# A fifth state of the lead stage's products on GpSimd, and its queues laid out anew

## The chip, the cores and the metric

One Trainium2 chip, 8 of its cores. Every core runs the same program on its own half of a sequence (4 sequences of 1024 rows, 512 rows to a core) and on the 512 rows before it, the lead. The metric is the time of one execution on the device, in microseconds (us), of the slowest core.

## The reference, cut to what matters

```python
# first block, on a layer-normed x
x_dbl = einsum('bld,ed->ble', x, W_xproj)            # 64 dt, 16 B, 16 C
delta = softplus(einsum('blr,dr->bld', dlt, W_dt) + b_dt)
A = -exp(A_log)                                       # 512 channels x 16 states
h = exp(delta * A) * h + delta * B * u                # scan over the sequence
y = sum over states of h * C  (+ x * D)
x = x + y
# second block
x = x + bitlinear(gelu(bitlinear(layernorm(x), w_fc)), w_proj)   # ternary weights
```

The state h at the start of a core's half is needed before its own scan can run. It is a sum over the lead rows: for each of 16 states n and 4 blocks a of 128 channels, the sum over t of exp(A * sum of later deltas) * delta * u * B.

## The kernel before

Channels lie on partitions (4 blocks of 128), time along the free dimension (512 columns). After a head that makes delta, u and the running sums `dsum` of the lead comes **the lead stage**: 64 steps (n, a). In each ScalarE makes the decay `exp(dsum * A)` (line 690, into a ring of 8 buffers), another engine makes delta*u*B, and VectorE multiplies the two and sums along the row in one instruction (line 1348), whose sum is the state at the start, `hst`.

The product delta*u*B comes in two ways. **By TensorE** (48 steps, `by_diagonal`, line 981): four fp32 matrix products of 128 columns of the transposed delta*u (`dut`) with diagonal matrices of B (`lead_dg`, one state's four made by one GpSimd instruction, line 519), into one of three PSUM banks in turn, which is free again when the step that read it is done. **By GpSimd** (16 steps, `direct`, line 533): one product of delta*u (`work_lead`) with a row of B spread over all partitions, into one of four `pp` buffers; it waits for the step four direct ones back. Since VectorE then has two SBUF operands, ScalarE writes that step's decay into the fourth PSUM bank, `da_direct` (`decay_direct`, line 698). There is one such bank: the decay of a direct step waits for the direct step before it to be done, and all later work of ScalarE queues behind it.

Every engine's queue holds the 64 steps in the same order, and between them the preparation of the core's own half, placed by hand at the step numbers in `AT`, `DIAG_AT` and `POOL_STEPS`: transposes and projections (`own_ut`, `own_dc`, `make_bt`, `make_z` on TensorE), their evacuations and the softplus parts (`evac_ut`, `evac_dc`, `evac_bt`, `abs_z`, `exp_z`, `log_z` on ScalarE), `one_plus`, `positive`, `add_ln` on VectorE, `correction` and `du` on GpSimd, and the ternary weights: `magnitudes` (ScalarE k = 1 to 3, VectorE both halves of k = 0), `gamma`, four roundings (line 341) and four clippings `sign` (line 351) on VectorE. An item placed at step i stands in its engine's queue before that step's work on ScalarE, VectorE and GpSimd, behind it on TensorE.

**After the steps** ScalarE makes `bs(0)` (four instructions, line 710) and then, in turns with the first decays of the own half, the four of `bs(1)`. TensorE makes own fills 0 to 3 (transposes of `bs(0)`, line 989), eight products of the skip path (line 999), fills 4 to 6 (of `bs(1)`) and then the first `gather` (line 1012) of what GpSimd multiplied from the first two scans (VectorE, line 1372; GpSimd, line 572). SyncE issues every DMA in order; ahead of the lead stage it stores the B rows of the direct states to DRAM, reads a piece of the weights and spreads the B rows over all partitions (lines 439 to 445).

Of the kernel before, what the change touches and what calls it, by code (L numbers as in the profile page):

```python
# [12 lines left out]
P = 128  # L13
# [13 lines left out]
def build(nc, x_own, x_lead, wx_t, wdt_t, b_dt, a_log, d_param, w_pieces, out):  # L27
    CH, D = x_own.shape
# [4 lines left out]
    ND = D // P  # L33
    NT = CH // P
# [6 lines left out]
    LEAD, OWN = 0, 1  # L41
# [14 lines left out]

    N_DIRECT = 4
    DIRECT = list(range(NS - N_DIRECT, NS))  # L60
    LEAD_DIAG = list(range(NS - N_DIRECT))
    BY_PE = [(n, a) for half in (0, 2) for n in (0, 1) for a in (half, half + 1)]
    BY_PE += [(n, a) for n in LEAD_DIAG[2:] for a in range(ND)]
    BY_POOL = [(n, a) for n in DIRECT for a in range(ND)]
    POOL_STEPS = [5, 8, 9, 11, 13, 15, 16, 18, 21, 24, 32, 37, 44, 50, 55, 62]
    lead_steps = []
    made = [0, 0]
    for i in range(STEPS):
        pool_turn = i in POOL_STEPS
        lead_steps.append(((BY_POOL if pool_turn else BY_PE)[made[pool_turn]], pool_turn, made[pool_turn]))  # L70
# [15 lines left out]
    for j, count, engine in [(0, 2, 'pool'), (2, 2, 'pool'), (4, 2, 'pool'), (6, 1, 'pool'), (7, 1, 'dve'),  # L86
# [5 lines left out]
    BS = 3  # L92
# [18 lines left out]
    OWN_BY_DVE = ('ln',)  # L111

    AT = dict(
        pe_lead_dut=3, warm_delta=28, warm_dut1=10, warm_dut2=0, warm_dut3=10,
        pe_ut0=3, pe_ut1=5, pe_ut2=6, pe_ut3=9, pe_dc0=7, pe_dc1=9, pe_dc2=13, pe_dc3=13, pe_bt=17, pe_z0=19, pe_z1=20,
        pe_z2=23, pe_z3=26, pe_gamma=19, pe_dut0=54, pe_dut1=54, dve_r0=25, dve_z0=30, dve_r1=28, dve_z1=41,
        dve_gamma=22, abs0=7, abs0b=16, abs1=0, abs2=8, skip_dg=31, act_lead_dut0=0, act_lead_dut1=0, act_lead_dut2=4,
        act_lead_dut3=5, act_ut0=8, act_ut1=11, act_dc=16, act_bt=18, act_z0=23, act_e0=24, act_z1=28, act_e1=28,
        act_ln=34, act_dut0=61, act_dut1=63, abs3=9, round0=24, round1=40, round2=42, round3=53, sign0=28, sign1=45,
        sign2=52, sign3=60, corr0=38, corr1=41, du0=42, du1=51, ln0=34, ln1=48,  # L120
    )

    x_own_t = x_own.rearrange("(t p) d -> p t d", p=P)
# [2 lines left out]
    c_dram = nc.dram_tensor("c_dram", (NS, CH), F32).ap()  # L126
    b_dram = nc.dram_tensor("b_dram", (N_DIRECT, CH), F32).ap()

    SKIP_FROM, SKIP_FIRST = 12, 2
    DIAG_AT = [None, None, 1, 1, 2, 14, 15, 36, 37, 41, 46, 56]  # L130

    with ExitStack() as ctx:
        def sb(name, shape, dt=F32):
# [5 lines left out]
        def sem(name):  # L139
            return ctx.enter_context(nc.semaphore(name))  # L140
# [3 lines left out]
        skip_dg = sb("skip_dg", [P, ND, P])  # L144
# [23 lines left out]
        work = [work_lead[:, :], xl[:, :, :].rearrange("p t d -> p (t d)")]  # L168
# [10 lines left out]
        hh = sb("hh", [P, 4, CH])  # L179
        pp = sb("pp", [P, 4, CH])  # L180
# [12 lines left out]
        cb = sb("cb", [P, CG, NS // CG * CH])  # L193
        bs = sb("bs", [P, BS, NT * D])

        lead_dg = bs[:, :, :].rearrange("p m f -> p (m f)").rearrange("p (j t q) -> p j t q", j=len(LEAD_DIAG), t=NT)
        spare = sb("spare", [P, F])


        raw = [cb[:, k, :] for k in range(CG)]  # L200
        raw += [work_lead[:, :], dsum[:, :, :].rearrange("p a t -> p (a t)")[:, 0:F], work[OWN], spare[:, :]]
        b_wide = hh

        y = ps("y", [P, NT, 512])
        dbu = ps("dbu", [P, 2, 512])
# [45 lines left out]
        b_wide_in = sem("b_wide_in")  # L251
# [15 lines left out]
        fill_done = sem("fill_done")  # L267
        direct_done = sem("direct_done")
# [153 lines left out]
        with nc.Block() as block:  # L422
            @block.sync
            def _(sp):
# [10 lines left out]
                for k in range(2):  # L435
                    sp.dma_start(raw[k], w_pieces[k]).then_inc(raw_in[k], 16)

                sp.wait_ge(dc_ready, 1)
                sp.dma_start(b_dram, dc[ONE - N_DIRECT:ONE, :]).then_inc(b_stored, 16)
                sp.dma_start(raw[2], w_pieces[2]).then_inc(raw_in[2], 16)  # L440
                sp.wait_ge(b_stored, 16)
                sp.dma_start(b_wide[:, :, :].rearrange("p n t -> p (n t)"),
                             b_dram.rearrange("n t -> (n t)").partition_broadcast(P)).then_inc(b_wide_in, 16)
                for k in range(3, CG):
                    sp.dma_start(raw[k], w_pieces[k]).then_inc(raw_in[k], 16)

# [22 lines left out]
            def _(pool):  # L469
# [51 lines left out]

                def direct(k, n, a):
                    if k == 0:
                        pool.wait_ge(b_wide_in, 16)
                    if k < ND:
                        pool.wait_ge(du_ready, a + 1)
                    if k >= 4:

                        pool.wait_ge(step_done, step_of_direct[k - 4] + 1)
                    else:  # L530

                        pool.wait_ge(delta_ready, ND)
                    nc.gpsimd.tensor_tensor(pp[:, k % 4], work[LEAD][:, a * CH:(a + 1) * CH], b_wide[:, n - DIRECT[0]],  # L533
                                            ALU.mult).then_inc(direct_done, 1)

                rstd(len(STAT_PARTS) - 1)
# [76 lines left out]
            def _(act):  # L613
# [86 lines left out]
                def scale_b(m, t):  # L700

                    n = OWN_SCALED[m]
                    if t == 0:
                        if m < BS:

                            act.wait_ge(fill_done, (m + 1) * ND * NT)
                        else:
                            act.wait_ge(fill_done, fill_of_own[OWN_SCALED[m - BS] * ND + ND - 1] + 1)
                    act.wait_ge(dut_ready, ND + t // 2 + 1)
                    nc.scalar.activation(bs[:, m % BS, t * D:(t + 1) * D], dut[:, OWN, t], ACT.Copy,  # L710
                                         scale=bt[:, OWN, t, n:n + 1]).then_inc(bs_ready, 1)
# [76 lines left out]
                for s in range(STEPS):  # L788
                    n, a = divmod(s, ND)
# [744 lines left out]
```

## Time and profile before

| | us |
|---|---|
| median of 3 runs | 245.29 (245.28 to 245.39) |
| the profiled execution | 245.27 |
| its span on the slowest core (core 0) | 243.5 |
| spans of all cores | 242.2 to 243.5 |
| busy: TensorE, VectorE, ScalarE, GpSimd | 222.7, 206.9, 194.1, 146.9 |

The profiled execution lies 1.8 us above its span and 0.02 us below the median. All engines work for most of the span, but not in the same stages, so the stages have to be read one by one: the lead stage runs from 33.8 to 95.1 us of the span. The busy time of a pipelined engine holds overlaps, so starts of neighbouring instructions say more than durations.

### The profile page before, as it was taken

The numbers are of one execution on the slowest core, as the hardware profiler recorded it, in microseconds if no ns is written. First come the engines' busy times: TensorE is split into PE (matmuls) and PEld (weight loads), VectorE is DVE, ScalarE is ACT, GpSimd is POOL, SyncE is SP. The second block draws the span as 40 slices with busy tenths as digits, with TensorE's granted clock in tenths as the row PEclk, the third lists the DMA queues.
The fourth block names the chain that finished last, engine by engine and source line by source line (L and its number), as shares of the span: only waits on it lengthen the run. The fifth ranks groups of instructions, "written<-read, shape, count | busy, mean of one in ns | idle before, by whom it ended". The sixth has DMA issues, their size and how long they took to land.

```text
span 243.5 us, 4552 instructions; the slowest of 8 cores (242.2 to 243.5 us)
## 1 busy us (share of the span) xinstructions
PE 222.7 (91%) x1610; PEld 180.5 (74%) x1610; DVE 206.9 (85%) x352; ACT 194.1 (80%) x333; POOL 146.9 (60%) x133
## 2 busy tenths in 40 slices
PE   5879889899887998899999998978899999999995
PEld 5847787678886998899988997966764445555574
DVE  2468997799999999999999999999965899899431
ACT  2338999999996699999999999995559778965420
POOL 3022689995583595999999999997576000031010
PEclk9999999999999999999999999999999999999999
DMA  6998900001206438950000000000000000001111
GB/s 125 258 324 253 288 23 4 1 5 61 114 1 207 140 109 249 285 223 0 3 3 0 3 0 0 3 0 0 3 1 4 0 0 0 3 0 43 43 45 45
DMA packets 4672, 17.47 MB, mean 72 GB/s; under 512 B 1237, under 2 KB 1493, under 8 KB 2986
## 3 DMA queue, kind: packets, MB, share of 16 engines
q1 hardware_dynamic: 4650, 17.18, 23.0%
q8 instruction: 13, 0.21, 0.3%
q14 instruction: 9, 0.07, 0.1%
HBM read 16.09 MB, written 1.09 MB: 71 GB/s over the span
## 4 chain that ended last, share of the span: by engine, by line
PE 49%; POOL 5%; DVE 5%; issue 1%; DVEq 0%; POOLq 0%
PE y L1108 11%; PE aux L1156 10%; PE y L1012 9%; PE aux L981 4%; PE dbu L981 4%; POOL pp L572 3%; PE aux L989 3%; DVE hh L1372 3%; PE y L1139 2%; POOL ut L572 2%; PE dbu L989 2%; PE dbu L1156 1%; PE dbu L329 1%; DVE ut L1372 1%; PE y L999 1%
## 5 line engine op out<-in xcount | busy, mean ns | idle before, releaser
L572 POOL TENSOR_TENSOR pp<-hh,cb 128x1024 f32<-128x1024 f32 (+2 forms) x24 | 50.7, 2128 | 5.9 <-DVE hh L1372 3.8
L690 ACT ACTIVATE w<-delta,neg_a 128x512 f32<-128x512 f32 x64 | 43.2, 707 | 0.4 <-DVE hh L1372 0.4
L981 PE MATMUL dbu<-bs,dut 128*128 128x128 f32 x256 | 32.4, 277 | 2.6 <-DVE w L1348 2.1
L981 PEld LDWEIGHTS dbu<-bs,dut 128*128 128x128 f32 x256 | 30.5, 192 | 4.9 <-issue 3.3
L690 ACT ACTIVATE w<-dsum,neg_a 128x512 f32<-128x512 f32 x48 | 31.4, 710 | 0.0
L710 ACT ACTIVATE bs<-dut,bt 128x512 f32<-128x512 f32 x44 | 30.9, 708 | 0.0
L1108 PE MATMUL y<-w,delta 128*128 128x512 f16 x128 | 28.9, 379 | 0.8 <-DVE delta L1431 0.8
L1012 PE MATMUL y<-ident,pp 128*128 128x128 f32 x172 | 26.7, 277 | 2.6 <-POOL pp L572 2.5
L1372 DVE TENSOR_TENSOR_SCAN hh<-w,hst,aux 128x512 f32<-128x512 f32 (+1 forms) x26 | 28.5, 1135 | 0.0
L1156 PE MATMUL aux<-w,cb 128*128 128x512 f16 (+1 forms) x128 | 26.8, 352 | 0.0
L1372 DVE TENSOR_TENSOR_SCAN hh<-w,hst,dbu 128x512 f32<-128x512 f32 (+1 forms) x22 | 24.7, 1163 | 0.3
L572 POOL TENSOR_TENSOR ut<-ut,cb 128x1024 f32<-128x1024 f32 (+1 forms) x11 | 23.9, 2175 | 1.1 <-DVE ut L1372 1.1
L602 POOL TENSOR_SCALAR tiny<-tiny 128x1 f32<-128x1 f32 x4 | 0.8, 190 | 39.0 <-ACT bs L832 39.0
L1012 PEld LDWEIGHTS y<-ident,pp 128*128 128x128 f32 x172 | 19.5, 141 | 5.1 <-POOL pp L572 3.9
L1108 PEld LDWEIGHTS y<-w,delta 128*128 128x128 f16 x128 | 12.4, 98 | 14.3 <-issue 1.0
L1348 DVE SCALAR_TENSOR_TENSOR w<-w,dbu 128x512 f32<-128x512 f32 x32 | 21.1, 679 | 1.1 <-PE dbu L981 1.1
L533 POOL TENSOR_TENSOR pp<-work_lead,hh 128x512 f32<-128x512 f32 x16 | 20.7, 1331 | 0.0
L1156 PEld LDWEIGHTS aux<-w,cb 128*128 128x128 f16 x128 | 12.4, 98 | 9.2 <-issue 0.2
L981 PE MATMUL aux<-bs,dut 128*128 128x128 f32 x128 | 17.3, 278 | 2.0 <-DVE w L1348 2.0
L981 PEld LDWEIGHTS aux<-bs,dut 128*128 128x128 f32 x128 | 15.6, 192 | 3.3 <-issue 3.3
L519 POOL TENSOR_TENSOR bs<-ident,bt 128x512 f32<-128x512 f32 x12 | 14.5, 1233 | 4.1 <-ACT bt L648 4.1
L989 PE MATMUL aux<-ident,bs 128*128 128x128 f32 x96 | 15.4, 274 | 1.5 <-DVE w L1348 0.6
(189 smaller groups left out, 504.6 us busy)
## 6 DMA issues: line engine op xcount, KB each, us to landing
cb<-in_w_pieces SPq DMA_DIRECT2D x4, 1024.0 KB, 10.6
cb<-c_dram SPq DMA_DIRECT2D x4, 1024.0 KB, 5.9
xl<-in_x_lead SPq DMA_DIRECT2D x4, 256.0 KB, 4.3
xo<-in_x_own SPq DMA_DIRECT2D x2, 512.0 KB, 9.7
hh<-b_dram SPq DMA_DIRECT2D x1, 1024.0 KB, 8.7
work_lead<-in_w_pieces SPq DMA_DIRECT2D x1, 1024.0 KB, 6.9
dsum<-in_w_pieces SPq DMA_DIRECT2D x1, 1024.0 KB, 10.8
xl<-in_w_pieces SPq DMA_DIRECT2D x1, 1024.0 KB, 13.8
```

Of the source, the lines that this page charges most:

```text
L519: nc.gpsimd.tensor_tensor(lead_dg[:, j] if c == LEAD else dg[j], ident[:, :].unsqueeze(1).to_broadcast([P, NT, P]), bt[:, c, :, n:n + 1].t ...
L533: nc.gpsimd.tensor_tensor(pp[:, k % 4], work[LEAD][:, a * CH:(a + 1) * CH], b_wide[:, n - DIRECT[0]], ALU.mult).then_inc(direct_done, 1)
L572: nc.gpsimd.tensor_tensor(out, state, rows, ALU.mult).then_inc(prod_pool, 1)
L690: nc.scalar.activation(da[:, g % DA], source, ACT.Exp, scale=neg_a[:, a, n:n + 1]).then_inc(exp_ready, 1)
L710: nc.scalar.activation(bs[:, m % BS, t * D:(t + 1) * D], dut[:, OWN, t], ACT.Copy, scale=bt[:, OWN, t, n:n + 1]).then_inc(bs_ready, 1)
L981: i = nc.tensor.matmul(fill[bank_of(f)][:, t * P:(t + 1) * P], dut[:, c, t, a * P:(a + 1) * P], lead_dg[:, j, t] if c == LEAD else dg[j][: ...
L989: i = nc.tensor.transpose(fill[bank_of(f)][:, t * P:(t + 1) * P], bs[:, m % BS, t * D + a * P:t * D + (a + 1) * P], ident[:, :])
L1012: i = nc.tensor.matmul(y[:, t, a * P:(a + 1) * P], pp_of(r)[:, t * P:(t + 1) * P], ident[:, :], is_transpose=True, start=False, stop=(s == ...
L1108: m = nc.tensor.matmul(zb[:, k], part[:, i, a * P:(a + 1) * P], w1[:, a, k * 512:(k + 1) * 512], start=(v == 0 and a == 0), stop=(v == 1 a ...
L1156: m = nc.tensor.matmul(acc[:, cols], part[:, i % 2, q * P:(q + 1) * P], w2[:, q, cols], start=(k == 0 and v == 0 and a == 0), stop=(k == H ...
L1348: nc.vector.scalar_tensor_tensor(da[:, i % DA], da[:, i % DA], 1.0, fill[bank_of(k)], ALU.mult, ALU.mult, accum_out=hst[:, s:s + 1]).then_ ...
L1372: nc.vector.tensor_tensor_scan(hh_of(r)[:, lo:hi], da[:, (STEPS + s) % DA, lo:hi], fill[bank_of(fill_of_own[r])][:, lo:hi], hst[:, s:s + 1 ...
```

## The change

States 11 to 15 are made by GpSimd instead of 12 to 15: 20 direct steps and 44 by TensorE, with 11 sets of diagonals instead of 12. The fifth state's row of B lies where the twelfth set of diagonals was (the end of `bs`); so the scaling that overwrites that buffer waits for all direct products. The B rows come by two DMAs instead of one (1 MB, and 256 KB). And all placements in the lead stage are other ones. The number of the steps, ScalarE's decays and VectorE's products stay.

```diff
-    N_DIRECT = 4
+    N_DIRECT = 5
-    POOL_STEPS = [5, 8, 9, 11, 13, 15, 16, 18, 21, 24, 32, 37, 44, 50, 55, 62]
+    POOL_STEPS = [4, 6, 9, 12, 14, 17, 19, 20, 22, 24, 28, 35, 36, 39, 45, 49, 52, 55, 57, 61]
     AT = dict(
-        pe_lead_dut=3, warm_delta=28, warm_dut1=10, warm_dut2=0, warm_dut3=10,
-        pe_ut0=3, pe_ut1=5, pe_ut2=6, pe_ut3=9, pe_dc0=7, pe_dc1=9, pe_dc2=13, pe_dc3=13, pe_bt=17, pe_z0=19, pe_z1=20,
-        pe_z2=23, pe_z3=26, pe_gamma=19, pe_dut0=54, pe_dut1=54, dve_r0=25, dve_z0=30, dve_r1=28, dve_z1=41,
-        dve_gamma=22, abs0=7, abs0b=16, abs1=0, abs2=8, skip_dg=31, act_lead_dut0=0, act_lead_dut1=0, act_lead_dut2=4,
-        act_lead_dut3=5, act_ut0=8, act_ut1=11, act_dc=16, act_bt=18, act_z0=23, act_e0=24, act_z1=28, act_e1=28,
-        act_ln=34, act_dut0=61, act_dut1=63, abs3=9, round0=24, round1=40, round2=42, round3=53, sign0=28, sign1=45,
-        sign2=52, sign3=60, corr0=38, corr1=41, du0=42, du1=51, ln0=34, ln1=48,
+        pe_lead_dut=3, warm_delta=37, warm_dut1=24, warm_dut2=6, warm_dut3=3, pe_ut0=4, pe_ut1=4, pe_ut2=5, pe_ut3=6,
+        pe_dc0=7, pe_dc1=12, pe_dc2=12, pe_dc3=12, pe_bt=18, pe_z0=24, pe_z1=24, pe_z2=24, pe_z3=24, pe_gamma=13,
+        pe_dut0=53, pe_dut1=54, dve_r0=24, dve_z0=30, dve_r1=31, dve_z1=39, dve_gamma=20, abs0=9, abs0b=0, abs1=2,
+        abs2=8, skip_dg=12, act_lead_dut0=1, act_lead_dut1=1, act_lead_dut2=5, act_lead_dut3=5, act_ut0=6, act_ut1=9,
+        act_dc=13, act_bt=19, act_z0=23, act_e0=25, act_z1=30, act_e1=30, act_ln=36, act_dut0=57, act_dut1=61, abs3=5,
+        round0=23, round1=43, round2=54, round3=58, sign0=24, sign1=56, sign2=63, sign3=63, corr0=35, corr1=41, du0=43,
+        du1=53, ln0=36, ln1=46,
     )
-    DIAG_AT = [None, None, 1, 1, 2, 14, 15, 36, 37, 41, 46, 56]
+    DIAG_AT = [None, None, 1, 1, 1, 10, 20, 32, 34, 41, 44]
-        b_wide = hh
+        b_wide = [hh[:, k] for k in range(ND)] + [bs[:, BS - 1, D * NT - CH:]]
                 sp.wait_ge(b_stored, 16)
-                sp.dma_start(b_wide[:, :, :].rearrange("p n t -> p (n t)"),
-                             b_dram.rearrange("n t -> (n t)").partition_broadcast(P)).then_inc(b_wide_in, 16)
+                sp.dma_start(hh[:, :, :].rearrange("p n t -> p (n t)"),
+                             b_dram[0:ND, :].rearrange("n t -> (n t)").partition_broadcast(P)).then_inc(b_wide_in, 16)
+                sp.dma_start(b_wide[ND], b_dram[ND, :].partition_broadcast(P)).then_inc(b_wide_in, 16)
                     if k == 0:
-                        pool.wait_ge(b_wide_in, 16)
+                        pool.wait_ge(b_wide_in, 2 * 16)
                         if m < BS:
-                            act.wait_ge(fill_done, (m + 1) * ND * NT)
+                            act.wait_ge(fill_done, min((m + 1) * ND * NT, len(BY_PE)))
+                            if m == BS - 1:
+                                act.wait_ge(direct_done, len(BY_POOL))
```

## Rows read from the trace of the kernel before

**Rows 1.** The chain of waits: start, duration (us), engine, tile, line.
```profile
97.79 2.39 POOL pp L572
...
100.31 0.63 PE y L1012 x4
100.94 0.44 PE aux L989 x4
...
101.82 0.89 PE dbu L981 x8
```

**Rows 2.** Busy time by stretch: stretch, length, then PE, PEld, DVE, ACT, POOL.
```profile
33.84:61.92 28.08, 26.22 (x181) 21.45 (x182) 24.31 (x67) 27.07 (x40) 24.45 (x21) 1.00 0.08 30
61.92:95.19 33.27, 29.26 (x243) 27.52 (x242) 32.98 (x83) 29.11 (x46) 23.10 (x15) 1.00 0.37 121
...
100.30:124.70 24.40, 24.39 (x218) 23.92 (x219) 24.40 (x22) 24.40 (x39) 24.40 (x11) 1.00 0.28 93
```

**Rows 3.** Timeline of VectorE: start, duration, idle before and its releaser in brackets.
```profile
33.84 0.66 DVE L1348 SCALAR_TENSOR_TENSOR w<-w,dbu 128x512 f32<-128x512 f32 x1
...
42.92 0.69 DVE L1345 SCALAR_TENSOR_TENSOR pp<-pp,aux 128x512 f32<-128x512 f32 x1 [1.33 <-ACT aux L698]
...
61.32 0.68 DVE L1227 TENSOR_SCALAR dut<-xl 128x1024 f32<-128x1024 f32 x1
61.92 0.68 DVE L1348 SCALAR_TENSOR_TENSOR w<-w,dbu 128x512 f32<-128x512 f32 x1
...
88.09 0.68 DVE L1345 SCALAR_TENSOR_TENSOR pp<-pp,aux 128x512 f32<-128x512 f32 x1
...
95.19 2.45 DVE L1372 TENSOR_TENSOR_SCAN hh<-w,hst,dbu 128x512 f32<-128x512 f32 x2
```

**Rows 4.** Three lines' instructions: ns min/median/max, first and last start.
```profile
L341 DVE TENSOR_SCALAR w<-cb,inv_gam x4: 1276/1280/1699, 55.9 to 85.3; 128x2048 int16<-128x2048 f32 x4
...
L351 DVE TENSOR_SCALAR w<-w x4: 682/894/1232, 60.3 to 91.4; 128x2048 f16<-128x2048 int16 x4
...
L533 POOL TENSOR_TENSOR pp<-work_lead,hh x16: 1274/1310/1777, 36.0 to 87.8; 128x512 f32<-128x512 f32 x16
```

**Rows 5.** Groups of instructions, lead stage: count, busy us, mean ns, idle before.
```profile
L500 POOL TENSOR_TENSOR dut<-xl,dut 128x1024 f32<-128x1024 f32 x2 | 4.7, 2372 | 3.8 <-DVE dut L1227 3.8
...
L1249 DVE TENSOR_TENSOR delta<-delta,xl 128x1024 f32<-128x1024 f32 x2 | 2.4, 1215 | 0.0
L1241 DVE SCALAR_TENSOR_TENSOR delta<-y,dut 128x1024 f32<-128x1024 f32 x2 | 2.4, 1214 | 0.0
```

**Rows 6.** Timeline of ScalarE in the head and the lead stage.
```profile
28.19 1.06 ACT L681 ACTIVATE dut<-y 128x512 f32<-128x512 f32 x2
...
40.31 1.91 ACT L617 ACTIVATE w<-cb 128x2048 f16<-128x2048 f32 x1
...
42.20 0.69 ACT L698 ACTIVATE aux<-dsum,neg_a 128x512 f32<-128x512 f32 x1
...
60.74 2.55 ACT L690 ACTIVATE w<-dsum,neg_a 128x512 f32<-128x512 f32 x4
...
89.44 1.00 ACT L684 ACTIVATE dut<-y 128x1024 f32<-128x1024 f32 x1
...
90.96 2.55 ACT L710 ACTIVATE bs<-dut,bt 128x512 f32<-128x512 f32 x4
```

**Rows 7.** Timeline of TensorE around both ends of the lead stage.
```profile
22.49 3.22 PE L329 MATMUL y<-ident 128*128 128x128 f32 x28
...
34.66 1.13 PE L981 MATMUL dbu<-bs,dut 128*128 128x128 f32 x8 [0.91 <-DVE w L1348]
...
98.47 1.09 PE L989 MATMUL dbu<-ident,bs 128*128 128x128 f32 x8 [0.37 <-ACT bs L710]
```

**Rows 8.** Timeline of the DMA queue (SP): start and length of the issue.
```profile
21.15 0.33 SPq L442 DMA_DIRECT2D hh<-b_dram  x1
```

**Rows 9.** The page's DMA issues: size, median us from issue to landing.
```profile
hh<-b_dram SPq DMA_DIRECT2D x1, 1024.0 KB, 8.7
```

More of the change, by code:

```diff
@@ L194, in build @@
         bs = sb("bs", [P, BS, NT * D])
-        lead_dg = bs[:, :, :].rearrange("p m f -> p (m f)").rearrange("p (j t q) -> p j t q", j=len(LEAD_DIAG), t=NT)
+        lead_dg = bs[:, :, :].rearrange("p m f -> p (m f)").rearrange("p (j t q) -> p j t q", j=BS * ND, t=NT)
         spare = sb("spare", [P, F])
@@ L532, in direct @@
                         pool.wait_ge(delta_ready, ND)
-                    nc.gpsimd.tensor_tensor(pp[:, k % 4], work[LEAD][:, a * CH:(a + 1) * CH], b_wide[:, n - DIRECT[0]],
+                    nc.gpsimd.tensor_tensor(pp[:, k % 4], work[LEAD][:, a * CH:(a + 1) * CH], b_wide[n - DIRECT[0]],
                                             ALU.mult).then_inc(direct_done, 1)
```

## Prediction

> **What bounds the kernel now.** I read the chain of waits first. From 100.3 us on it runs through TensorE without a gap for 24 us, fill after gather, and it enters that run from a product of GpSimd, 97.79 plus 2.39, at the first gather at 100.31 [rows 1]. The busy time by stretch agrees: TensorE is busy 24.39 of 24.40 us there [rows 2]. So whatever the lead stage gains must arrive as an earlier first gather; what reaches it later is a loss of the same size. Next the stretches of the lead stage itself: VectorE has 24.31 busy of 28.08 us and then 32.98 of 33.27 [rows 2], TensorE 29.26 of the latter. So VectorE bounds the lead stage, its idle time there is 3.77 + 0.29 = 4.06 us, and nearly all of it lies in the first 28 us, where ScalarE is busy 27.07 of 28.08. Third, the timelines of VectorE and ScalarE, for what ended the idle time: the longest wait, 1.33, is for a decay which ScalarE could begin only after 1.91 of weight magnitudes [rows 3, 6].
>
> **What the change takes away and adds.** TensorE loses four fills of 0.89 [rows 1], 3.56 us. This is off the path, since TensorE waits for VectorE to free banks, the longest time 0.91 [rows 7]. GpSimd gains four products of 1.31 and loses one set of diagonals: less than 5.2 us more, in queue time that it has (24.45 of 28.08 and 23.10 of 33.27 busy [rows 2, 4]). VectorE and ScalarE keep all 64 steps: a direct step costs them as much as another. So the whole removal is worth nothing by itself; the time hangs on the new order. It is worth at most VectorE's 4.06 of idle time.
>
> **DMA.** The second B load is 256 KB ahead of the fourth weight piece. The first load starts at 21.15 and lands 8.7 later, at 29.9 [rows 8, 9]. A quarter of its time more, 2.2, gives 32.1, and GpSimd's first product stands behind the diagonals and starts at 36.0 [rows 4]; ScalarE reads that weight piece at 36.0 in the new order. Both hidden, with 4 us to spare; without cover it would cost those 2.2.
>
> **The walk, start to step 28.** I go through the new queues with starts of this trace. A VectorE instruction follows the one ahead 0.07 before its end: a step costs 0.60 to 0.61 [rows 3], an instruction of 1024 columns (`positive`, `add_ln`, a magnitude half) 1.14 [rows 5], a rounding 1.21 and a clipping 0.61 at their shortest [rows 4]. A decay costs ScalarE 0.61, as (2.55 - 0.71) / 3, an evacuation of 1024 columns 0.9, a magnitude 1.89 (40.31 to 42.20), and its result is with VectorE 0.72 after its start (42.20 to 42.92) [rows 3, 6].
> ScalarE starts at 28.19 as before. The second transposition of delta*u now stands behind 24 warm-up transposes instead of 10, at 3.22 / 28 = 0.11 each [rows 7], so its evacuation waits 0.9 for it and ends at 30.7. Then, in order: decay 1, magnitude 1 and decays 2, 3 and 4 to 35.0, two evacuations and magnitude 3 to 37.9, decay 5 to 38.5, an evacuation, decays 6 and 7 to 40.6, magnitude 2 to 42.5, decay 8 at 42.51.
> VectorE starts as now at 33.84 [rows 3], first with a magnitude half (moved from step 16). Step 3 waits 0.2 for its fill (the bank comes free after step 0), step 5 starts at 38.8 (wait 0.5), step 6 at 40.1 (0.7), step 8 at 43.25: 1.9 of wait behind magnitude 2. With the other magnitude half and then step 9, step 12 starts at 46.86. From there the waits are short: 0.55 at step 13 (ScalarE's evacuation stands behind three projections of TensorE), 0.2 each at 19 and 22, 0.15 at 20. Steps 19 and 20 are neighbours and both direct: decay 20 starts only when step 19 is done, which would cost 0.8 (0.69 of decay and the wait on both sides against a step of 0.61), but `gamma`'s four small instructions lie between and cover it; the pair 35, 36 is covered likewise by `add_ln` of 1.14. TensorE's four z in a block at step 24 lie beside round0, and ScalarE gets to them just as they end. GpSimd is idle at clipping 0, so that one is short.
> Step 28 then starts at 61.0. Before, it started at 61.92 with the second `one_plus` of 0.60 (61.32 to 61.92) already done [rows 3]: compared like with like 61.6 against 61.9. **The first 28 us are thus 0.3 better, not 4.**
>
> **Step 28 to the end.** From 28 to 55 VectorE has 27 steps (16.5), `one_plus` 0.6, two `positive` and two `add_ln` 4.56, two roundings 2.4 and waits of 0.5 (0.26 at step 30 behind ScalarE's `abs_z` and `exp_z`, 0.22 at step 34 for a bank): step 55 starts at 85.6, against 88.09 before [rows 3]. But clippings 1 to 3 and rounding 3 now come after it, 0.61 x 3 + 1.21 = 3.0, with 9 steps of 5.5: scans begin at 94.1 if nothing collides, at 95.0 if clipping 1 and rounding 3 take their longest (1.23 and 1.70, so 0.55 + 0.42 more [rows 4]), against 95.19 [rows 3]. With 2.4 of two scans and 2.4 of product the gather's operand is there, as before, 5.1 after that: 99.2 to 100.1.
> **ScalarE is what comes last instead.** Its decay 57 waits for the direct step 55 (done at 86.3). Behind it stand decays 58 to 60, the second evacuation of the own half (0.9), decays 61 to 63: 7 x 0.61 + 0.9 = 5.2, so `bs(0)` starts at 91.5, against 90.96 [rows 6]. Before, TensorE's fill 4 came 98.47 - 90.96 = 7.51 after that start, and it had waited 0.37 for ScalarE [rows 6, 7]. The same turns give 99.0 now. Three fills of 0.44 [rows 1] bring the first gather to 100.4, against 100.31. Its operand is there, so nothing else is later.
>
> **Sum.** The profiled execution was 245.27, 1.8 above its span and 0.02 below the median; 245.27 + 0.1 = **245.4**.
>
> **A rule that speaks against it.** Beside GpSimd a clipping took 1.23 instead of 0.68 and a rounding 1.70 instead of 1.28, and a product of GpSimd 1.78 instead of 1.31 [rows 4]. The Trainium skill, SBUF — State Buffer, section "Who interferes with whom", states that VectorE in a two-port mode and GpSimd share a port pair under an exclusive lock, and whoever comes second blocks fully. By that rule GpSimd's five own diagonals, which follow its last product from 85 on, meet clipping 1 and rounding 3, and the scans begin at 95.0 and not at 94.1, which ScalarE's later end hides. The trace agrees in kind, by the long and the short instructions named above; the sum is the same by either.
>
> **Rivals.** *Faster:* VectorE gets to step 55 earlier than I walk. Both of the paths at the end hang on that step, so each microsecond of it is one at the end. For it: the waits of steps 13 to 34 add up to 1.6 in my walk, while in the whole second stretch VectorE waits 0.29 now [rows 2], and TensorE has 3.56 less to do in them. Two thirds of them gone: 245.4 - 1.1 = 244.3; all of them 243.8. Against: most are for ScalarE, whose work is the same. A variant in which TensorE was the bound gives 245.27 - 3.56 = 241.7; VectorE's 0.29 idle speaks against it.
> *Slower, by collisions at the end:* four VectorE instructions in two-port form follow step 55. If GpSimd is late, because its second `du` or its last products slip, its diagonals run beside all four: 3 x 0.55 + 0.42 = 2.07 on 94.1 gives 96.2, the first gather at 101.3, and 246.3. It decides from 1.2 us of collisions on, since up to 95.3 ScalarE hides them.
> *Slower, by the ring at steps 35 and 36:* ScalarE's second `log_z` waits for GpSimd's second correction (2.37 [rows 5]) behind `one_plus`, and decay 36 behind both. In my walk it is ready 0.18 before VectorE wants it. If the correction is late by 1, VectorE and everything behind it is late by 0.8: 246.2. It decides once the correction ends after 67.6.
> *That the change does not do what it says:* I see no such case; 44 fills and 20 products have to show.
>
> **How the numbers follow.** A measurement of this kernel can tell about 0.2%, 0.5 us, from no change. No difference within that (244.9 to 245.8, the forecast's own range) 0.40; faster 0.34, of it 0.02 the TensorE variant; slower 0.26, half for each mechanism. The range takes in all of the faster case's waits and the slower cases with some addition, 243.8 to 246.6.
>
> **What would show it.** Right: VectorE's idle time in its first 28 us about 4 again, the longest wait at step 8 behind a magnitude; step 55 near 85.6; scans from 94.1 to 95.0; `bs(0)` from 91.5; fill 4 waiting for ScalarE for over 1 us; the first gather within 0.4 of 100.3 and waiting for nothing of GpSimd. Wrong: scans behind 95.3 with clippings of 1.2; a first gather before 99.8; a granted clock under 1.00; or a time that moves while the first gather does not, since I let everything behind it shift unchanged.

## The result, and the profile after

The changed kernel takes 247.86 us, median of 4 runs (247.49 to 247.92), against 245.28 for the kernel before on the same chip: ratio 1.0104, 95% interval 1.0092 to 1.0116. It is **2.58 us slower**. The forecast was 245.4, no change, with a range that ended at 246.6. The profiled execution took 247.81, 1.8 above its span, which is the same distance as before.

The spans and granted clocks by core of the changed kernel; before, the clock was 0.999 to 1.000 on all eight:

```profile
core 0: 244.4 us, clock 0.993
...
core 3: 246.0 us, clock 0.986
core 4: 245.7 us, clock 0.986
core 5: 244.0 us, clock 0.993
```

The busy time by stretch of the changed kernel, core 3, for the stretches of [rows 2]; the columns are as there, and the third number from the end is the granted clock (1.00 is 2.4 GHz, 0.50 is 1.2 GHz):

```profile
33.80:61.92 28.12, 25.83 (x184) 21.47 (x183) 24.27 (x69) 27.19 (x42) 24.14 (x21) 1.00 0.12 39
61.92:95.19 33.27, 25.87 (x210) 24.29 (x210) 33.10 (x78) 28.52 (x44) 27.93 (x19) 0.98 0.22 77
...
92.00:96.00 4.00, 3.52 (x20) 2.97 (x20) 4.00 (x13) 4.00 (x7) 1.54 (x2) 0.72 0.51 180
96.00:100.00 4.00, 3.49 (x17) 3.41 (x17) 3.91 (x5) 4.00 (x8) 0.75 (x1) 0.50 0.99 250
```

TensorE is 3.39 us less busy in the second stretch, close to the four fills it lost, and VectorE has still no idle time there (0.17). VectorE's own instructions became longer, as the next view shows. And TensorE's granted clock is down behind 92: 0.72 in the mean from 92 to 96, and 0.50, its lower level, from 96 to 100.

VectorE's timeline (start, duration, idle time ahead in brackets), after; "..." marks lines left out:

```profile
43.25 0.69 DVE L1351 SCALAR_TENSOR_TENSOR w<-w,dbu 128x512 f32<-128x512 f32 x1 [1.81 <-ACT w L691]
...
46.81 0.68 DVE L1348 SCALAR_TENSOR_TENSOR pp<-pp,aux 128x512 f32<-128x512 f32 x1
...
55.21 1.62 DVE L341 TENSOR_SCALAR w<-cb,inv_gam 128x2048 int16<-128x2048 f32 x1
...
57.97 0.68 DVE L1230 TENSOR_SCALAR dut<-xl 128x1024 f32<-128x1024 f32 x1
...
61.00 0.68 DVE L1348 SCALAR_TENSOR_TENSOR pp<-pp,aux 128x512 f32<-128x512 f32 x1
...
64.01 1.34 DVE L1230 TENSOR_SCALAR dut<-xl 128x1024 f32<-128x1024 f32 x1
...
68.56 1.33 DVE L1252 TENSOR_TENSOR delta<-delta,xl 128x1024 f32<-128x1024 f32 x1
...
75.20 1.71 DVE L341 TENSOR_SCALAR w<-cb,inv_gam 128x2048 int16<-128x2048 f32 x1
...
86.46 0.68 DVE L1348 SCALAR_TENSOR_TENSOR pp<-pp,aux 128x512 f32<-128x512 f32 x1
...
87.07 1.57 DVE L351 TENSOR_SCALAR w<-w 128x2048 f16<-128x2048 int16 x1
...
89.77 1.86 DVE L341 TENSOR_SCALAR w<-cb,inv_gam 128x2048 int16<-128x2048 f32 x1
...
96.57 1.28 DVE L1375 TENSOR_TENSOR_SCAN hh<-w,hst,dbu 128x512 f32<-128x512 f32 x1
```

Steps 12 and 28 start at 46.81 and 61.00, step 55 at 86.46, the scans at 96.57. Between, six instructions are long: rounding 0 (1.62 at 55.21), the second `one_plus` (1.34, where the first took 0.68), the first `add_ln` (1.33; 1.21 in [rows 5]), rounding 1 (1.71), clipping 1 (1.57) and rounding 3 (1.86). The shortest rounding took 1.28 and the shortest clipping 0.68 in both kernels. Beside each of them GpSimd is at work, as its timeline shows: two diagonal sets beside rounding 0, products beside `one_plus`, a diagonal set beside `add_ln`, products beside rounding 1, and four of the five own diagonal sets beside clipping 1 and rounding 3:

```profile
53.70 2.05 POOL L520 TENSOR_TENSOR bs<-ident,bt 128x512 f32<-128x512 f32 x2
...
61.05 3.76 POOL L534 TENSOR_TENSOR pp<-work_lead,hh 128x512 f32<-128x512 f32 x3
...
67.75 1.06 POOL L520 TENSOR_TENSOR bs<-ident,bt 128x512 f32<-128x512 f32 x1
...
73.31 2.52 POOL L534 TENSOR_TENSOR pp<-work_lead,hh 128x512 f32<-128x512 f32 x2
75.79 2.25 POOL L534 TENSOR_TENSOR pp<-work_lead,bs 128x512 f32<-128x512 f32 x1
...
82.28 4.79 POOL L534 TENSOR_TENSOR pp<-work_lead,bs 128x512 f32<-128x512 f32 x3
87.03 5.50 POOL L520 TENSOR_TENSOR delta<-ident,bt 128x512 f32<-128x512 f32 x4
```

The product at 75.79 took 2.25 instead of 1.27, beside rounding 1, which had started at 75.20: the delay goes both ways. (The last three products, 4.79 instead of 3.76, hold one that lay beside rounding 2; that rounding took its 1.28.) TensorE's timeline at the end of the lead stage, after, for [rows 7]:

```profile
92.38 2.52 PE L984 MATMUL dbu<-bs,dut 128*128 128x128 f32 x16 [1.87 <-DVE w L1351]
...
97.51 1.91 PE L992 MATMUL aux<-ident,bs 128*128 128x128 f32 x8
99.21 2.60 PE L1002 MATMUL y<-skip_dg,ut 128*128 128x128 f32 x16
101.65 1.04 PE L992 MATMUL dbu<-ident,bs 128*128 128x128 f32 x8
...
102.96 0.60 PE L1015 MATMUL y<-ident,pp 128*128 128x128 f32 x4
```

It stopped for 1.87 while VectorE was held up by clipping 1 and rounding 3, since the bank for its next fill, that of step 62, comes free only with step 58, which stands behind both. Behind that stop its clock fell to 1.2 GHz, where eight transposes took 1.91 and the skip products 2.60 (1.04 and 1.95 in e1, below). The cores differ in this: the clock was down for longest on cores 3 and 4 (mean 0.986), and the time is that of the slowest core. The first gather stands at 102.96, against 100.31 in [rows 1]. **What follows it takes as long as before**: 246.0 - 103.0 = 143.0 to the end of the span, before 243.5 - 100.3 = 143.2.

### The profile page after: what moved, and what is told of

The parts are those of the page before. It is cut to its first block, busy times and chain, and to the rows that moved or that the text cites. A ratio compares the mean times of both kernels' runs of the same rounds, so it can differ in the third digit from the quotient of the medians.

```text
span 246.0 us, 4533 instructions; the slowest of 8 cores (244.0 to 246.0 us)
## 1 busy us (share of the span) xinstructions
PE 222.7 (91%) x1600; PEld 181.8 (74%) x1600; DVE 208.3 (85%) x352; ACT 194.4 (79%) x333; POOL 151.4 (62%) x136
## 4 chain that ended last, share of the span: by engine, by line
PE 51%; POOL 4%; DVE 4%; issue 0%; DVEq 0%; POOLq 0%
PE y L1111 11%; PE aux L1159 10%; PE y L1015 9%; PE aux L984 4%; PE dbu L984 4%; PE aux L992 3%; PE dbu L992 2%; POOL pp L573 2%; DVE hh L1375 2%; PE y L1142 2%; POOL ut L573 2%; PE y L1002 2%; PE dbu L1159 1%; PE dbu L329 1%; DVE ut L1375 1%; PE dbu L1142 1%
## 5 line engine op out<-in xcount | busy, mean ns | idle before, releaser
L984 PE MATMUL dbu<-bs,dut 128*128 128x128 f32 x240 | 31.3, 280 | 6.9 <-DVE w L1351 6.9
L984 PEld LDWEIGHTS dbu<-bs,dut 128*128 128x128 f32 x240 | 29.1, 194 | 9.4 <-issue 8.2
L691 ACT ACTIVATE w<-dsum,neg_a 128x512 f32<-128x512 f32 x44 | 29.2, 710 | 0.0
L1351 DVE SCALAR_TENSOR_TENSOR w<-w,dbu 128x512 f32<-128x512 f32 x30 | 20.0, 681 | 2.7 <-ACT w L691 2.1
L534 POOL TENSOR_TENSOR pp<-work_lead,hh 128x512 f32<-128x512 f32 x16 | 20.1, 1280 | 1.0 <-DVE pp L1348 1.0
L699 ACT ACTIVATE aux<-dsum,neg_a 128x512 f32<-128x512 f32 x20 | 13.6, 681 | 5.2 <-DVE pp L1348 5.0
L984 PE MATMUL aux<-bs,dut 128*128 128x128 f32 x112 | 15.1, 278 | 2.7 <-DVE w L1351 2.7
L992 PE MATMUL aux<-ident,bs 128*128 128x128 f32 x96 | 16.2, 286 | 1.0 <-DVE hh L1375 0.6
L984 PEld LDWEIGHTS aux<-bs,dut 128*128 128x128 f32 x112 | 13.6, 192 | 3.4 <-issue 2.3
```

The source lines that it names most:

```text
L691: nc.scalar.activation(da[:, g % DA], source, ACT.Exp, scale=neg_a[:, a, n:n + 1]).then_inc(exp_ready, 1)
L699: nc.scalar.activation(da_direct, dsum[:, a, 0:CH], ACT.Exp, scale=neg_a[:, a, n:n + 1]).then_inc(exp_ready, 1)
L984: i = nc.tensor.matmul(fill[bank_of(f)][:, t * P:(t + 1) * P], dut[:, c, t, a * P:(a + 1) * P], lead_dg[:, j, t] if c == LEAD else dg[j][: ...
L992: i = nc.tensor.transpose(fill[bank_of(f)][:, t * P:(t + 1) * P], bs[:, m % BS, t * D + a * P:t * D + (a + 1) * P], ident[:, :])
L1351: nc.vector.scalar_tensor_tensor(da[:, i % DA], da[:, i % DA], 1.0, fill[bank_of(k)], ALU.mult, ALU.mult, accum_out=hst[:, s:s + 1]).then_ ...
```

## The experiments

All times below of "the start" are from VectorE's first instruction of the lead stage on the same core (33.84 in [rows 3]), so that cores can be compared. They are starts of instructions in the timelines. Where cores differ, the ends are given. Each ratio is to the kernel before on the same chip; the last column counts cores of the profiled execution.

| kernel | time | ratio to before, interval | step 28 | step 55 | bs(0) | scans | first gather | cores with a clock under 0.999 |
|---|---|---|---|---|---|---|---|---|
| before | 245.28 | | 28.08 | 54.25 | 57.12 | 61.35 | 66.47 | 0 |
| after | 247.86 | 1.0104 [1.0092, 1.0116] | 27.20 | 52.65 | 58.59 | 62.8 to 63.3 | 67.9 to 69.2 | 8 |
| e1 busy gap | 246.58 | 1.0049 [1.0036, 1.0061] | 27.20 | 52.65 | 58.58 | 62.75 | 67.88 | 0 |
| e2 own diagonals early | 248.46 | 1.0119 [1.0104, 1.0135] | 28.30 | 54.32 | 60.25 | 64.1 to 64.5 | 69.2 to 69.6 | 4 |
| e3 both | 247.95 | 1.0103 [1.0089, 1.0117] | 28.30 | 54.32 | 60.26 | 64.07 | 69.18 | 6 |
| e4 weights as before | 251.04 | 1.0227 [1.0213, 1.0241] | 27.56 | 57.34 | 63.27 | 66.6 to 67.2 | 72.2 to 72.5 | 8 |
| e5 middle apart | 247.47 | 1.0090 [1.0077, 1.0102] | 27.20 | 53.1 to 54.0 | 59.0 to 59.9 | 63.2 to 64.1 | 68.3 to 69.2 | 7 |
| e6 all apart | 247.61 | 1.0098 [1.0084, 1.0112] | 27.20 | 53.6 to 54.0 | 59.6 to 59.9 | 63.5 to 63.8 | 68.6 to 68.9 | 8 |
| e7 before, late weights | 245.87 | 1.0023 [1.0014, 1.0033] | 28.08 | 51.67 | 56.45 | 61.92 | 67.04 | 0 |
| e8 no own diagonals | 246.23 | 1.0042 [1.0028, 1.0056] | 27.20 | 52.66 | 58.59 | 62.0 | 67.46, 67.75 | 4 |
| e9 late part | 247.22 | 1.0083 [1.0069, 1.0096] | 27.20 | 54.3 to 56.2 | 59.6 to 60.9 | 63.1 to 65.1 | 68.5 to 70.2 | 6 |
| e10 both parts | 247.97 | 1.0087 [1.0058, 1.0115] | 26.18 | 53.2 to 55.2 | 58.5 to 60.1 | 62.1 to 64.1 | 67.4 to 69.2 | 3 |
| e11 gap and head | 245.66 | 1.0018 [1.0009, 1.0027] | 26.18 | 51.64 | 57.57 | 61.75 | 66.87 | 0 |
| e12 gap, head, late | 245.37 | 1.0006 [0.9997, 1.0015] | 26.18 | 51.64 | 57.57 | 61.49 | 66.61 | 0 |

**e1: the clock alone.** The two suspects are the fall of the clock and the long instructions of VectorE. Filler transposes keep TensorE busy in the gap and change nothing for VectorE:

```diff
+                    if i == 62:
+                        pe.wait_ge(dut_ready, ND + 1)
+                        keep_warm(y[:, 0], 15)
```

> The changed kernel, with 15 transposes of the identity into a free PSUM bank put on TensorE in front of the fill of step 62, where it stood idle for 1.87 us before its granted clock fell to half. Theory A (the collisions with GpSimd put VectorE 1.2 us late at the end of the lead stage, and the fall of the clock behind TensorE's idle time adds the rest): clock 1.000 on all cores, the first gather 67.6 to 67.8 us after the lead stage's start instead of 68.2 to 69.2, time 246.4 to 246.8. Rival B (the clock is a by-product; the late VectorE alone sets the time): clock 1.000 or not, the time stays within 0.4 us of 247.9.

246.58, clock 1.000 on every core, step 55 and scans where they were. TensorE's timeline of this kernel, core 1; 15 transposes fill the gap of 1.87 but for 0.23, and the skip products take 1.95 again:

```profile
90.18 1.80 PE L329 MATMUL y<-ident 128*128 128x128 f32 x15
92.21 2.02 PE L984 MATMUL dbu<-bs,dut 128*128 128x128 f32 x16 [0.23 <-DVE w L1354]
...
96.91 1.04 PE L992 MATMUL aux<-ident,bs 128*128 128x128 f32 x8
97.79 1.95 PE L1002 MATMUL y<-skip_dg,ut 128*128 128x128 f32 x16
99.73 1.09 PE L992 MATMUL dbu<-ident,bs 128*128 128x128 f32 x8
...
101.52 0.63 PE L1015 MATMUL y<-ident,pp 128*128 128x128 f32 x4 [0.26 <-POOL pp L573]
```

So **the clock is 1.28 of the 2.58** (247.86 - 246.58; 1.35 by the two ratios), shown by taking it away. It is the price on the slowest core: in the changed kernel core 6, whose clock fell too (0.993), has its first gather at 67.88 as here, and cores 3 and 4 have theirs at 69.0 and 69.2. The other 1.30 (1.20 by e1's ratio) is a first gather 1.41 later than before, which waits for GpSimd's product of the scans, so for VectorE.

**e2 and e3: the own diagonals moved to earlier steps**, to take them from beside clipping 1 and rounding 3; they get a semaphore of their own (not shown). e3 has the fillers of e1 as well.

```diff
+                    for j, at in enumerate([35, 35, 43, 53, 53]):
+                        if i == at:
+                            diagonal(OWN, j, OWN_DIAG[j])
...
-                for j, n in enumerate(OWN_DIAG):
-                    diagonal(OWN, j, n)
```

> The changed kernel, with the five sets of diagonals of the own half on GpSimd moved from behind its last product into its idle time ahead of steps 35, 43 and 53 (a semaphore of their own). Clipping 1 and rounding 3 then have nothing of GpSimd beside them. Theory A: clipping 1 takes 0.7 instead of 1.57 us, rounding 3 takes 1.3 instead of 1.86, TensorE's wait before step 62 shrinks from 1.87 to below 0.6, its clock stays at 1.000, and the first gather comes 67.4 us after the start (bound by ScalarE): 246.1 to 246.5. Rival B (only VectorE's lateness counts): the same two instructions are short, 1.4 us less on VectorE, so 246.3 to 246.6, whatever the clock does. Rival C (the durations have nothing to do with GpSimd): both stay long, 247.9.

> Both of the former edits. Theory A: the transposes add nothing where the gap is gone: as with the diagonals early, 246.1 to 246.5, or up to 0.3 more since they stand in front of two fills. If the clock still fell with the diagonals early, this one is faster than that by what the fall cost.

Both ranges were missed, and show the cause from the other side. The diagonals placed at 35 ran as soon as GpSimd's queue let them, at 55.74, when VectorE was at step 23, beside VectorE's clipping 0 and first `one_plus`, which were short in the changed kernel. VectorE's timeline of e2, core 3:

```profile
57.40 0.93 DVE L352 TENSOR_SCALAR w<-w 128x2048 f16<-128x2048 int16 x1
58.25 1.53 DVE L1232 TENSOR_SCALAR dut<-xl 128x1024 f32<-128x1024 f32 x1
```

0.68 became 0.93, 0.68 became 1.53, and step 28 came 1.1 later; later ones met other instructions (rounding 2 1.77, the second `add_ln` 1.71). Rounding 3 became short as expected (1.28), but not clipping 1 (1.78): GpSimd's last three products, pushed from 82.28 to 85.26, now stood beside it. In e2 the clock fell near 94 on cores 2 and 3, the slowest, with first gathers at 69.6; with the fillers of e3 it did not fall there, and e3 is 0.51 faster. In e3 the clock fell on six cores between 60 and 68 us of the span, and their first gathers are those of the other two, 69.2 on all: a fall in which TensorE is not what is waited for costs nothing.

**e4: the weights' roundings and clippings back at the steps they had before** (round1=40, round2=42, round3=53, sign0=28, sign1=45, sign2=52, sign3=60), all else as changed.

> The changed kernel with only VectorE's roundings 1 to 3 and clippings 0 to 3 at the steps of the kernel before (40, 42, 53; 28, 45, 52, 60). Theory A: step 55 comes about 1.8 to 2.4 us later on VectorE (one rounding and two clippings more ahead of it), so ScalarE's bs(0) is later by as much, but VectorE's end is about 1 us earlier; the idle time of TensorE before step 62 is below 1 us and the clock stays at 1.000. First gather at 69.2 to 69.8 after the start by ScalarE's path: 247.9 to 248.6. Rival B (the placement behind step 55 is the whole loss): back to within 0.5 of 245.3.

251.04, far worse than I expected. Two roundings now stand beside GpSimd's products and take 2.3 each (VectorE, core 7):

```profile
73.59 2.28 DVE L341 TENSOR_SCALAR w<-cb,inv_gam 128x2048 int16<-128x2048 f32 x1
...
77.00 2.30 DVE L341 TENSOR_SCALAR w<-cb,inv_gam 128x2048 int16<-128x2048 f32 x1
```

and TensorE stopped for 3.13 behind them, with a fall of its clock on six cores. Step 55 came 4.7 later than in the changed kernel, where I expected 1.8 to 2.4, and `bs(0)` with it. TensorE then waited for `bs(0)`, and the clock fell behind that wait on all cores (core 7):

```profile
99.61 1.16 PE L992 MATMUL dbu<-ident,bs 128*128 128x128 f32 x8 [3.58 <-ACT bs L713]
```

Places that do beside one queue of GpSimd do not carry over to another.

**e5 and e6: the long instructions moved to where GpSimd rests.** e5 is e1 with the second `one_plus` at step 33 and rounding 1 at 46 (dve_r1=33, round1=46). e6 has the same two, clipping 1 at 63, rounding 3 at 62, and 20 filler transposes ahead of the first own fill in place of e1's 15.

> The kernel with the 15 transposes, and two of VectorE's instructions moved to where GpSimd waits: the second one_plus from step 31 to 33, rounding 1 from step 43 to 46. Theory A (they took 1.34 and 1.71 us because a GpSimd product held the shared port): one_plus 0.7, rounding 1 1.3; step 55 0.5 to 1.1 us earlier after the stage's start (51.6 to 52.2 instead of 52.65), and the time 0.5 to 1.1 us less than with the transposes alone: 245.5 to 246.1. Rival (the two are long wherever they stand, or another engine takes the place): step 55 stays at 52.6, time stays at 246.6.

> The same two moves, and also clipping 1 from step 56 to 63 and rounding 3 from 58 to 62, behind GpSimd's own diagonals; 20 transposes of the identity ahead of the first own fill in place of the 15 at step 62. Theory A: all four instructions short, VectorE's end 2.0 to 2.6 us earlier than in the changed kernel (first scan 60.3 to 60.9 after the start instead of 62.8), step 55 at 51.6 to 52.2, and then ScalarE's path sets the first gather, step 55 + 14.8 = 66.4 to 67.0: 245.2 to 245.8, with clock 1.000. Rival (the four fills less or the one buffer of the direct decays cost time by themselves): 246.5 or more with VectorE's end early.

The instructions became short as expected (`one_plus` 0.69, rounding 1 1.28; in e6 rounding 3 1.31), and the time did not follow. `one_plus` at 33 is what GpSimd's second correction waits for, so that began 0.6 later (65.76 - 33.53 = 32.2 from the start, against 65.43 - 33.80 = 31.6), ScalarE's `log_z` waited for it, decay 36 behind it, VectorE for that, and TensorE for VectorE's banks. ScalarE and TensorE of e5:

```profile
68.17 1.06 ACT L676 ACTIVATE xl<-xl 128x1024 f32<-128x1024 f32 x1 [1.03 <-POOL dut L501]
```

```profile
71.33 2.54 PE L984 MATMUL dbu<-bs,dut 128*128 128x128 f32 x16 [2.64 <-DVE w L1354]
```

The clock fell behind that stop on seven cores in e5 and eight in e6. The one core of e5 that kept 1.000 reached step 55 at 53.06, the others at 53.5 to 54.0, against 52.65 in e1: even without a fall the ring took back the 1.1 that the two instructions saved and 0.4 more. (On that core the first `add_ln`, now beside the correction, took 1.79 instead of 1.33, but VectorE waited another 0.62 for decay 36 after it, so the ring set the time there.) That is the second of the prediction's slower rivals, at its place: it was not what the change did, but it stood right beside it.

**e7: the change's late places in the kernel before** (sign1=56, round3=58, sign2=63, sign3=63), nothing else.

> The kernel before, with only clippings 1 to 3 and rounding 3 put where the changed kernel has them (steps 56, 63, 63 and 58). Theory A (the clock falls behind an idle time of TensorE that two long VectorE instructions in a row make, whatever the number of fills): TensorE waits about 1.5 us or more near step 60, and its granted clock falls below 1.000 on some cores: 245.8 to 247.3. Rival (the four fills that are gone thin TensorE's work out over the whole stretch, and only that lets the clock fall): clock 1.000 on all cores, time within 0.7 of 245.4.

245.87, by its ratio 0.56 above before. Step 55 is 2.6 earlier, as work was moved behind it, and the scans are 0.57 later: clipping 1 takes 1.45 and rounding 3 1.52 there. TensorE with its 48 fills never stopped as long as in the changed kernel (TensorE, core 7), and its clock stayed:

```profile
91.16 1.13 PE L981 MATMUL dbu<-bs,dut 128*128 128x128 f32 x8 [0.31 <-DVE w L1348]
...
95.66 1.07 PE L989 MATMUL aux<-ident,bs 128*128 128x128 f32 x8 [1.60 <-DVE w L1348]
```

So the late places are a loss by themselves, and they do not bring the fall of the clock by themselves. That is what the rival expected, but its reason, the fills, is not separated: e7 has 48 fills and also the other placements of the kernel before. The waits of 0.31 here and 1.87 in the changed kernel are for the same thing, the bank of step 58. TensorE wanted it 0.45 earlier in the changed kernel (56.71 from the start, here 57.16), and VectorE did that step 1.11 later (57.75, here 56.64).

**e8: GpSimd makes no own diagonals**, and TensorE does not wait for them; the fills concerned take what the buffers hold, so this kernel leaves that part of the work out.

```diff
-                for j, n in enumerate(OWN_DIAG):
-                    diagonal(OWN, j, n)
...
```

> The changed kernel without GpSimd's five sets of diagonals of the own half (the fills of the states concerned then take what is in the buffers), without extra transposes and with every other instruction in its place. Theory A: clipping 1 takes 0.7 instead of 1.57 us and rounding 3 1.3 instead of 1.86; TensorE's wait at step 62 falls from 1.87 to about 0.5 us, so its clock stays at 1.000; the first gather comes 67.4 after the start, by ScalarE's path: 246.0 to 246.4. Rival (GpSimd has no part in the two long instructions, or the clock falls for another reason than that wait): both long, or clock below 1.000 and 247 or more.

246.23, inside what was expected, but not by the way that was expected: TensorE's wait ahead of the fill of step 62 fell to 1.17 and not to 0.5, behind it TensorE waited 2.06 for ScalarE's `bs`, and the clock fell on four cores. Clipping 1 takes 0.68 and rounding 3 1.28, and the scans start at 62.0. This shows that the own diagonals made those two long. But the first gather, 67.46 on the cores with a full clock, is only 0.42 earlier than in e1: there it no longer waits for VectorE but for ScalarE's `bs` (TensorE, core 5):

```profile
95.10 1.09 PE L991 MATMUL dbu<-ident,bs 128*128 128x128 f32 x8 [2.06 <-ACT bs L711]
...
100.00 1.09 PE L991 MATMUL dbu<-ident,bs 128*128 128x128 f32 x8 [1.15 <-ACT bs L711]
```

On the four cores where the clock fell, behind the same wait (2.06 to 2.08), the gather is 0.29 later.

**e9 and e10: the late part again, and an easier head.** e9 moves rounding 1 to 46, clipping 1 to 63, rounding 3 to 62, the second evacuation of the own half to 63, `du(1)` to 54 and GpSimd's direct step 55 to 53, with 20 fillers at the end. e10 adds warm_dut1=10, abs0b=4, abs0=8: ten warm-up transposes ahead of the second delta*u in place of 24, and both magnitude halves of VectorE at other steps.

> The changed kernel, with one_plus back at step 31 and the late part laid out so that VectorE's long instructions meet an idle GpSimd: rounding 1 at step 46, rounding 3 at 62, clipping 1 at 63; the direct step 55 moved to 53 and du 1 behind it, so that GpSimd makes that product while it waits, and ScalarE's second evacuation at step 63; 20 transposes of the identity ahead of the first own fill. Theory A (collisions and the clock are all of the loss): clock 1.000, step 55 at 52.0 to 52.4 after the start, first scan at 61.0 to 61.6 instead of 62.8, first gather at 66.1 to 66.7 (66.47 in the kernel before): 244.9 to 245.7, no slower than before. Rival (20 direct steps on one buffer for their decays, or the four fills less, cost by themselves): first gather after 67.0, 246 or more.

> The same, with the head of the lead stage eased as well: 10 warm-up transposes instead of 24 ahead of the second transposition, and VectorE's two magnitude halves ahead of steps 4 and 8 instead of 0 and 9, where it waits. TensorE and ScalarE are without idle time from 36 to 50 us, so what they start earlier they end earlier: step 12 at 11.8 to 12.1 after the start instead of 13.0, and if that carries through, the first gather at 65.0 to 65.7: 243.8 to 244.6, faster than both kernels. If a later wait takes it back: within 0.3 of the former run.

Both missed: two direct steps side by side (52, 53) want the one bank of `da_direct` and VectorE waited 0.76 for that decay, rounding 1 met the product for 53 (1.81), rounding 2 met GpSimd too (1.38 to 2.17), and TensorE stopped for 2.35, with a fall on six cores (three in e10). But e10's head did what it should: step 12 at 11.87 instead of 13.02, step 28 at 26.18 instead of 27.20, and on the cores with a full clock all later starts of e9 1.04 earlier, to the gather (67.42 against 68.46). e10's ten times fall into two groups, 245.4 to 245.8 (two) and 247.9 to 248.2 (eight); in the profiled one, of the second group, the spans follow the clock:

```profile
core 3: 246.2 us, clock 0.993
core 4: 242.8 us, clock 1.000
```

**e11 and e12: what had worked, put together.** e11 is e1 with the head of e10. e12 adds clipping 1 at 63, rounding 3 at 62 and 20 fillers ahead of the first own fill.

```diff
-        pe_lead_dut=3, warm_delta=37, warm_dut1=24,
+        pe_lead_dut=3, warm_delta=37, warm_dut1=10,
...
-        dve_gamma=20, abs0=9, abs0b=0, abs1=2,
+        dve_gamma=20, abs0=8, abs0b=4, abs1=2,
```

> The changed kernel with the 15 filler transposes ahead of TensorE's fill of step 62 (246.58 so far) and the easier head of VectorE and ScalarE: ten warm-up transposes in place of 24 ahead of the second delta*u, a magnitude half moved from step 0 to step 4 and the other from 9 to 8. If the loss is collisions plus clock, and the head's 1.0 us is carried through the ring as it was before (step 12 at 11.87 and step 28 at 26.2 behind the start): step 55 at 51.65, scans at 61.75, first gather at 66.85 behind the start, granted clock 1.00 on all cores, 245.6. If the middle gives the microsecond back (the ring at steps 35 and 36 waits for GpSimd's correction, or new collisions): step 55 at 52.6 again and 246.4 to 246.6. If TensorE, which then reaches step 36 earlier, stops there for over 2 us and its clock falls: 247 or more.

> As the run with the easier head, and clipping 1 moved from step 56 to 63 and rounding 3 from 58 to 62, with 20 more filler transposes ahead of TensorE's first own fill. Those moves made the part from step 55 to the scans 9.84 instead of 10.10 before. If VectorE's end sets the first gather: scans at 61.5, first gather at 66.6, 245.3 to 245.4, the same as the kernel before. If ScalarE's own half is what comes last (bs(0) behind decay 57 and the evacuations, at 57.6): no change against the run with the easier head, 245.6. Clock 1.00 by either.

Both came out as expected: 245.66 and 245.37, gathers at 66.87 and 66.61, clock full on all cores. e12 differs from the kernel before by nothing that can be measured, and its first gather stands 5.12 behind the scans, as before and in e1, so VectorE's end sets it. ScalarE's path is close behind: fill 4 waits 0.26 for it (TensorE, core 2):

```profile
98.96 1.09 PE L992 MATMUL dbu<-ident,bs 128*128 128x128 f32 x8 [0.26 <-ACT bs L713]
...
100.48 0.63 PE L1015 MATMUL y<-ident,pp 128*128 128x128 f32 x4
```

No version of the fifth state was faster than the kernel before. VectorE and ScalarE have the same 64 steps in both. The four fills that TensorE lost lie behind step 28, where VectorE waited 0.29 in all before.

## Why the prediction was wrong

**What held.** *The head*: step 12 was forecast at 46.86 and started at 46.81; the longest wait was 1.81 at step 8, behind the magnitude. That step 28 then started at 61.00, forecast 61.0, is luck: VectorE's waits at steps 13 to 22 came to 0.64 instead of the 1.1 of the walk, and rounding 0, counted at its shortest, took 1.62 instead of 1.28 beside GpSimd. *The path of ScalarE*: `bs(0)` hangs on step 55. Step 55 came 0.9 later than forecast (52.65 from the start, forecast 51.76), `bs(0)` too (58.59, forecast 57.66), and fill 4 stands 7.51 behind it in e1 (92.22 to 99.73), as forecast. With that 0.93 the forecast gather, 66.56 from the start, would be 67.49; e8, where only this path counts, has 67.46. *What lies behind the gather* moved unchanged. *The DMA* delayed no product: the first one started at 36.0, as before.

**The first step that failed: "two-port" meetings were priced at two instructions.** ("Two-port" is the prediction's word for VectorE's roundings, clippings and `one_plus`, which were longer beside GpSimd in the rows above.) The sum had 0.55 for clipping 1 and 0.42 for rounding 3, both behind step 55, and hid them behind ScalarE up to 95.3. Measured, in the rows above, besides rounding 0: three between steps 28 and 55, `one_plus` 0.66, `add_ln` 0.12 and rounding 1 0.43, together 1.21, less 0.3 of waits that I had put in and that did not come; and the two behind it at 0.89 and 0.58 instead of 0.55 and 0.42. The three bring step 55, and by ScalarE the gather, 0.9 later; the two behind it bring the scans to 62.75 and, over what ScalarE hides, another 0.42 (e1 against e8). Against the kernel before that is 67.46 - 66.47 = 0.99 and 0.42, the 1.41 that the full clock leaves. That GpSimd makes the instructions long is shown (e8 for the two behind step 55, e5 for two of the three ahead of it), and so is the 0.42. The 0.99 is a sum of rows: no run takes the three away without moving something else, as e5 did; that a shift ahead of step 55 arrives at the gather whole is seen in e11, where 1.0 did. I had walked GpSimd's queue only to ask whether its product was in time, not what it was doing while each of VectorE's roundings, clippings, `one_plus` and `add_ln` ran. The Trainium skill, SBUF — State Buffer, section "Who interferes with whom", which the prediction set beside its sum as making no difference to it, also says that a VectorE instruction with two SBUF inputs contends with a GpSimd instruction that reads SBUF, and that the order of issue decides which of the two waits. The traces here agree with both: `add_ln` took 1.33 to 1.80 beside GpSimd and 1.21 alone, and the product of GpSimd at 75.79 took 2.25 instead of 1.27 beside rounding 1, which had started first.

**The second: the clock was left at 1.00.** The prediction named a lower clock as a sign against it and gave it no price and no chance. It wrote the four fills off as worth nothing because TensorE waits for VectorE anyway. That was true of the time they take. But the wait that the new order opened, 1.87 ahead of the fill of step 62, had no term in the sum, and the fall of the clock behind it cost 1.28 (e1). How much of that wait comes from the lost fills, and how much from VectorE's later step 58, is open (e7).

**The rivals.** The one that names collisions at the end came nearest: it put the scans at 96.2 and the time at 246.3 if all four late instructions met GpSimd. Only two did, at a higher price, the early ones were not in it, and the scans without a fall are at 96.6 (33.84 + 62.75) and the time 246.58. The ring at steps 35 and 36 did not decide in the changed kernel: the correction ended at 67.80, after the 67.6 that the prediction named, and ScalarE waited 0.47 for it, but VectorE, itself late by `one_plus`, not at all; e5 and e6 show that 0.6 later it does. The faster rival was half there: VectorE's waits at steps 13 to 34 came to 0.81 instead of the 1.6 of the walk, and the longer instructions took more than that back. VectorE's idle time in its first 28 us was 28.12 - 24.27 = 3.85, as forecast, most of it for ScalarE.

**The part of the sum that I let pass.** Step 12 starts at 13.0 from the start in the changed kernel and at 11.86 before. The walk had those waits, and I set against the kernel before only step 28 (0.3 better, like with like) and did not ask what the head's 1.1 was worth. e10 to e12 take those waits away, and 1.0 comes back at the gather whole.

## What to carry to other kernels

Where instructions of two engines make each other longer, as VectorE's and GpSimd's do here, walk both queues against each other in time and price every meeting, on both sides; an instruction placed by step number drifts as soon as the other queue changes. A wait of an engine that is not the bound can still cost, as TensorE's did by its clock: look for the longest wait that a new order opens, and fill it. And price a delay in the head of a ring of steps by what it is worth at the end.

## What was not expected of the hardware

A stretch at half of TensorE's clock began at the end of, or behind, single waits of 1.87 (changed kernel), 2.06 to 2.08 (e8), 2.35 (e9, e10), 2.62 to 2.64 (e5, e6) and 3.58 (e4), and not at one of 1.60 (e7). But the length of the wait does not decide it here. Cores that ran the same program with the same wait differ: the clock fell on four of eight in e8, six in e9, three in e10 and seven in e5. In the changed kernel it fell on all eight in the profiled execution, and in another of its four executions cores 5 and 6 kept 1.000. A wait of 1.82 near 81 us in e5 and e6 was followed by a fall on no core, one of 2.39 near 61 us in e2 on two, and on cores 2 and 3 of e2 the clock fell near 94 us, at a wait of 1.28. The same kind of fall cost 1.28 where TensorE was waited for and nothing where it was not (e3). Why some cores fall and others do not was not tried and stays open.
